# A ring of three PSUM banks for scores and turns, a reordered prologue, and values in query halves

## What was changed

Scores and turns share banks 4, 5 and 7 in one ring, in the order of the program; each waits until what stood in its bank three places earlier has been read. Turns still wait for the turn before them. The values of a key tile are computed in two halves of 256 queries, one in each step, and the copy out of a group comes one step later. In the prologue the second batch's x is loaded and normalised by itself, the maxima of group 0 are turned before the last product of the keys and the products of the values, the shift rows of group 0 are sent ahead of the last load of the group, of the constants and of the context's values, and the statistics of batches 2 and 3 come after the first 26 maxima.

```diff
-    if behind and s == 1:
+    if behind and s == 2:
         yield "copy_out", g - 1
...
-    if 2 <= c <= STEPS and c % 2 == 0:
-        yield "values", (s // 2 - 1) % KT
+    if 2 <= c <= STEPS + 1:
+        yield ("values0", "values1")[c % 2], (s // 2 - 1) % KT
...
-PROJECT_FROM = {2: 14, 3: 106}
+PROJECT_FROM = {2: 12, 3: 104}
...
+RING = (4, 5, 7)
+def ring_of():
+    score_at, turn_at, holds = {}, {1: 2}, {2: ("turn", 1)}
+    for c in range(STEPS + PERIOD):
+        for what, n in steps_at(c):
+            if what == "scores":
+                for j in range(2):
+                    score_at[2 * c + j + 1] = len(holds) + 2
+                    holds[len(holds) + 2] = ("score", 2 * c + j + 1)
+            elif what in SHARED:
+                turn_at[len(turn_at) + 1] = len(holds) + 2
+                holds[len(holds) + 2] = ("turn", len(turn_at))
+    return score_at, turn_at, holds
...
-        def scores_bank(c, j):
-            return bank(j if c > STEPS - LEAD and c % 2 else 4 + j)
-        MISC = bank(7)
+        def scores_bank(n):
+            return bank(RING[SCORE_AT[n] % len(RING)])
+        def misc(n):
+            return bank(RING[TURN_AT[n] % len(RING)])
...
             load_group(0, 2)
-            store_qk(1)
+            store_qk(1, (0,))
+            shifts.step()
+            shift_rows(0)
+            store_qk(1, (1,))
             load_group(0, 3)
...
-            for b in range(1, B):
-                load_ctx_v(b)
-            shifts.step()
-            shift_rows(0)
-            wait_stored(1)
...
+            dve.wait_ge(x1_in, 16)
+            norm_of(1)
...
             for u in range(LEAD):
                 row_max(u)
+            dve.wait_ge(x_in_s, 16)
+            others = range(2 * QT, B * QT)
+            link(moments(others, lambda t: x_sb[:, t, :]))
+            variance(others)
...
+            def wait_ring(at):
+                held, n = RING_HOLDS.get(at - len(RING), (None, 0))
+                if held == "score":
+                    pe.wait_ge(exp_done, n)
+                elif held == "turn":
+                    pe.wait_ge(misc_free, n)
+            def take_turn():
+                if turn.n:
                     pe.wait_ge(misc_free, turn.at())
                 turn.step()
+                wait_ring(TURN_AT[turn.n])
+                return misc(turn.n)
...
-            for m in range(4):
-                if m >= 2:
-                    pe.wait_ge(hi_done, 4 + m - 1)
+            for m in range(3):
+                if m == 2:
+                    pe.wait_ge(hi_done, 4 + 1)
                 product_qk(m, bank(4 + m % 2)).then_inc(qkv_ready, 1)
                 units(2)
-            for j in range(2):
-                product_v(j, bank(6 + j)).then_inc(qkv_ready, 1)
-                units(2 - j)
-            pe.wait_ge(v_out, 4)
-            turn_max(0, first=True)
+            units(2)
+            turn_max(0)
+            pe.wait_ge(hi_done, 4 + 2)
+            product_qk(3, bank(5)).then_inc(qkv_ready, 1)
+            units(3)
+            product_v(0, bank(6)).then_inc(qkv_ready, 1)
+            units(3)
+            pe.wait_ge(misc_free, 1)
+            product_v(1, bank(7)).then_inc(qkv_ready, 1)
             units(LEAD - unit.n)
...
-                                if c == STEPS - LEAD + 1 and j == 0:
-                                    pe.wait_ge(max_done, STEPS)
-                                elif c >= STEPS - LEAD + 2:
-                                    pe.wait_ge(exp_done, st.at(-3))
-                                elif 1 <= c <= STEPS - LEAD:
-                                    pe.wait_ge(exp_done, st.at(-1))
-                                pe.matmul(scores_bank(c, j), k6[rows, col, kt * P:(kt + 1) * P], q6[rows, col, :],
+                                st.step()
+                                wait_ring(SCORE_AT[st.n])
+                                pe.matmul(scores_bank(st.n), k6[rows, col, kt * P:(kt + 1) * P], q6[rows, col, :],
                                           start=True, stop=True).then_inc(st_ready, 1)
...
+                            at = slice(half * T // 2, (half + 1) * T // 2)
                             for hh in range(HG):
                                 slot = 2 * (hh % 2) + hh // 2
-                                mm = pe.matmul(bank(6)[hh * 2 * D:(hh + 1) * 2 * D, :],
-                                               v_ones[:, n, g % G * HG + hh, :], pexp[n % NP][:, slot, :],
-                                               start=(n == 0), stop=(n == KT - 1))
-                            mm.then_inc(pv_done, 1)
+                                mm = pe.matmul(bank(6)[hh * 2 * D:(hh + 1) * 2 * D, at],
+                                               v_ones[:, n, g % G * HG + hh, :], pexp[n % NP][:, slot, at],
+                                               start=(n == 0 and half == 0), stop=(n == KT - 1),
+                                               skip_group_check=True)
+                            if half == 1:
+                                mm.then_inc(pv_done, 1)
```

More of the change, by code:

```diff
@@ L96, in steps_at @@
         yield LAST_EARLY[c], B - 1
-PROJECT_FROM = {2: 14, 3: 106}
[L100 to L103, removed]
+PROJECT_FROM = {2: 12, 3: 104}
+PROJECT_AT = {0: ["ctx_load"], 3: ["ctx_cut"], 4: ["xn"], 5: ["ctx_store"], 12: ["xn_t0"], 14: ["xn_t1"], 16: ["prj_m0"],
+              18: ["prj_m1"], 19: ["lo_q"], 20: ["prj_m2"], 22: ["prj_m3"], 23: ["lo_k", "qk_store"], 24: ["prj_v0"],
+              26: ["prj_v1"]}
+FILL_AT, WEIGHTS_AT = 40, 150
 ROUTE_AT = {9: ["attn_t0"], 10: ["attn_t1"], 11: ["proj0"], 12: ["stats0"], 13: ["proj1"],
@@ L117 @@
           "prj_v0", "prj_v1")
+RING = (4, 5, 7)
[11 more added lines that the diff above has]
+    return score_at, turn_at, holds
+SCORE_AT, TURN_AT, RING_HOLDS = ring_of()
 class Tally:
@@ L253, in build @@
         chain_v, chain_p = sem("chain_v"), sem("chain_p")
-        x0_in = sem("x0_loaded")
+        x0_in, x1_in = sem("x0_loaded"), sem("x1_loaded")
         consts_in, x_in_s, w_in, vctx_in, ctxk_in = (sem(n) for n in (
@@ L327, in store_ctx, with store_qk @@
                         .then_inc(cparts_out, 16)
-            def store_qk(b):
-                for half, dram in enumerate((q_dram[b], k_dram[b, :, :, TC:NKEY])):
+            def store_qk(b, halves=(0, 1)):
+                for half in halves:
+                    dram = (q_dram[b], k_dram[b, :, :, TC:NKEY])[half]
                     at = slice(2 * half, 2 * half + 2)
@@ L434, in steps @@
                         elif what == "fill":
+                            for b in range(1, B):
+                                load_ctx_v(b)
                             for piece in range(4):
@@ L582, in _ @@
             cut_qk(1, 0)
-            cut_qk(1, 1)
             turn.step()
             cut_max()
[L587 to L590, removed]
+            cut_qk(1, 1)
             def add_bias(b):
                 rows = x_sb[:, b * QT:(b + 1) * QT, :]
+                if b == 0:
+                    pool.wait_ge(gates_done, 1)
+                    pool.wait_ge(consts_in, 4 * 16)
+                    pool.tensor_scalar(bias_row[:, :], bias_row[:, :], tanh_g[:, 1:2], None, ALU.mult)
+                    link(pool.tensor_scalar(b_row[:, :], b_row[:, :], tanh_g[:, 0:1], None, ALU.mult))
                 pool.wait_ge(xn_done, b + 1)
@@ L598, in normalise @@
             def normalise(b):
+                pool.wait_ge(norm_done, 2)
                 if b == 2:
@@ L630, in steps @@
                             pool.tensor_tensor(rows, rows, prj[:, half, :], ALU.add).then_inc(x1_added, 1)
-                        if what == "values":
+                        if what == "values0":
                             pv.step()
@@ L715, in _, with evict @@
             st, kt_n, turn, oc, rt, tmax = (Tally() for _ in range(6))
-            def evict(dst, scale=1.0, src=MISC):
+            def evict(dst, scale=1.0, rows=P, cols=512):
                 turn.step()
                 act.wait_ge(misc_ready, turn.at())
-                return act.activation(dst, src, ACT.Identity, scale=scale).then_inc(misc_free, 1)
+                return act.activation(dst, misc(turn.n)[0:rows, 0:cols], ACT.Identity, scale=scale).then_inc(misc_free, 1)
             def cut_high(n, k):
@@ L733, in turn_max @@
                 tmax.step()
-                evict(neg_m[:, :], -1.0, MISC[0:SLOTS_PER_GROUP, 0:P])
+                evict(neg_m[:, :], -1.0, SLOTS_PER_GROUP, P)
             def copy_xnT(k, src):
@@ L784, in _ @@
                 copy_qk(1, m, bank(4 + m % 2)).then_inc(hi_done, 1)
+                if m == 2:
+                    turn_max()
             for j in range(2):
@@ L803, in steps @@
                                 act.wait_ge(st_ready, st.at())
-                                act.activation(buf[:, 2 * pair + j, :], scores_bank(c, j), ACT.Exp).then_inc(exp_done, 1)
```

(96 more changed lines are left out.)

21 lines of the change are left out of this document (11 added, 10 removed).

## What the kernel has to compute

```python
def reference(x, ctx_2048, g_xattn, g_ffn, w_qkv, w_proj, b_proj, router_w, w1, w2, bias):
    # attention
    qkv = (x @ w_qkv.T).reshape(B, N, 3, H, D).transpose(2, 0, 3, 1, 4)
    ...
    k = jnp.concatenate([extra_k, k], axis=2)
    v = jnp.concatenate([extra_v, v], axis=2)
    attn = jnp.einsum('bhnd,bhmd->bhnm', q * scale, k).astype(jnp.float32)
    attn = jax.nn.softmax(attn, axis=-1).astype(dtype)
    out = jnp.einsum('bhnm,bhmd->bhnd', attn, v)
    out = out.transpose(0, 2, 1, 3).reshape(B, N, C)
    return out @ w_proj.T + b_proj
    # top level
    x = x + jnp.tanh(g_xattn[0]) * _L0_xattn_ref(_layernorm(x), ctx_2048, w_qkv, w_proj, b_proj)
    x = x + jnp.tanh(g_ffn[0]) * _L0_ffn_ref(_layernorm(x), router_w, w1, w2, bias)
```

## Baseline

| what | us |
|---|---|
| median of three runs | 782.41 |
| profiled execution, its own time | 776.62 |
| span of that execution | 774.9 |
| TensorE busy | 652.8 (84%) |
| VectorE busy | 472.4 (61%) |
| ScalarE busy | 441.0 (57%) |
| first score matmul begins | 71.40 |
| steady stretch 103 to 486, TensorE busy | 336.03 of 383 |
| the same, VectorE busy | 279.47 |
| the same, ScalarE busy | 252.84 |
| stretch 486 to 535 (no maxima any more), TensorE busy | 39.01 of 49 |

### One profiled run, no edit

One profiled execution on the slowest core, in us unless ns is written; L12 is line 12 of the kernel. 1 busy time (PEld: TensorE's weight loads), 2 busy tenths in 40 slices (PEclk: granted clock), 3 DMA queues, 4 the chain that ended last, 5 costly groups with the idle time before them and its releaser, 6 DMA issues.

```text
span 774.9 us, 10642 instructions
## 1 busy us (share of the span) xinstructions
PE 652.8 (84%) x3768; PEld 351.9 (45%) x3768; DVE 472.4 (61%) x750; ACT 441.0 (57%) x790; POOL 246.8 (32%) x286
## 2 busy tenths in 40 slices
PE   4887888888988868898888898976249999999994
PEld 2442232322333222343332343322139888999894
DVE  5677674478798834578888778601624654445640
ACT  1421675577767645576677776776206765556750
POOL 5240141111011751111171020521244545654443
PEclk9995899999999979999999999999559999999998
DMA  7696061683342461507334400103061553545222
GB/s 260 179 260 155 30 116 27 144 219 86 41 62 36 115 137 57 115 3 160 61 102 56 62 2 2 55 28 110 5 194 27 160 134 79 158 122 148 49 23 27
DMA packets 48548, 73.69 MB, mean 95 GB/s; under 512 B 6588, under 2 KB 31781, under 8 KB 48504
## 3 DMA queue, kind: packets, MB, share of 16 engines
q1 hardware_dynamic: 41784, 63.52, 33.8%
q0 software_dynamic: 6720, 9.61, 6.3%
HBM read 46.33 MB, written 27.36 MB: 95 GB/s over the span
## 4 chain that ended last, share of the span: by engine, by line
PE 64%; DVE 12%; ACT 9%; POOL 5%; issue 4%; DMA 2%; SPq 2%; POOLq 0%; DVEq 0%; ACTq 0%
PE ps L1314 15%; PE ps L1331 13%; PE ps L1472 12%; PE ps L1484 11%; DVE mx L962 6%; ACT pexp L804 6%; PE ps L1232 4%; PE ps L1238 2%; PE ps L1372 2%; POOL slot_rows L661 1%; PE ps L1363 1%; PE ps L1339 1%; PE ps L1196 1%; SPq L356 1%; POOL out L689 1%
## 5 line engine op out<-in xcount | busy, mean ns | idle before, releaser
L962 DVE TENSOR_REDUCE mx<-ps 128x1 f32<-128x1024 f32 x256 | 310.9, 1222 | 120.5 <-PE ps L1196 119.0
L804 ACT ACTIVATE pexp<-ps 128x512 f32<-128x512 f32 x512 | 278.1, 597 | 105.7 <-PE ps L1314 104.3
L1314 PE MATMUL ps<-q,k 50*128 50x512 f32 x512 | 210.8, 476 | 44.9 <-ACT pexp L804 41.1
L1196 PE MATMUL ps<-k,q 48*128 48x512 f32 x512 | 211.4, 480 | 7.6 <-DVE mx L962 6.5
L1314 PEld LDWEIGHTS ps<-q,k 50*128 50x128 f32 x512 | 83.5, 189 | 208.1 <-ACT pexp L804 176.1
L1331 PE MATMUL ps<-pexp,v_ones 128*32 128x512 f32 x1024 | 141.5, 625 | 8.7 <-ACT pexp L804 8.6
L1196 PEld LDWEIGHTS ps<-k,q 48*128 48x128 f32 x512 | 84.5, 192 | 23.4 <-DVE mx L962 20.4
L868 ACT ACTIVATE hid<-ps 128x512 f32<-128x512 f32 x64 | 38.3, 599 | 90.8 <-PE ps L1472 84.5
L1484 PE MATMUL ps<-w_hi,hid_hi 128*128 128x256 f32 x256 | 72.4, 283 | 0.0
L1484 PE MATMUL ps<-w_hi,hid_lo 128*128 128x256 f32 x256 | 71.9, 281 | 0.0
L1484 PE MATMUL ps<-w_lo,hid_hi 128*128 128x256 f32 x256 | 71.8, 281 | 0.0
(11 more groups left out here) (151 smaller groups left out, 702.5 us busy)
## 6 DMA issues: line engine op xcount, KB each, us to landing
w_raw<-w SPq DMA_DIRECT2D x16, 1024.0 KB, 7.3
k<-k_parts SPq DMA_DIRECT2D x90, 128.0 KB, 5.2
q<-q_parts SPq DMA_DIRECT2D x90, 64.0 KB, 5.0
slot_rows<-empty SPq DMA_DIRECT2D x4, 1036.0 KB, 11.5
xe<-slot_rows SPq DMA_DIRECT2D x7, 518.0 KB, 4.2
ctxk<-ctx_kT SPq DMA_DIRECT2D x4, 512.0 KB, 4.7
v_stash<-ctx_v SPq DMA_DIRECT2D x4, 512.0 KB, 8.7
k_parts<-ctx_hi SPq DMA_DIRECT2D x4, 512.0 KB, 5.2
```

The costliest lines, as they stand in the source:

```text
L804: act.activation(buf[:, 2 * pair + j, :], scores_bank(c, j), ACT.Exp).then_inc(exp_done, 1)
L962: dve.reduce_max(mx[:, u // SLOTS_PER_GROUP % 2, at:at + 1], bank(2 * (u % 2), 2).rearrange("p a t -> p (a t)"), AX_X).then_inc(max_done, 1)
L1196: mm = pe.matmul(bank(2 * (u % 2) + at), q6[rows, col, qt * P:(qt + 1) * P], k6[rows, col, at * 512:(at + 1) * 512], start=True, stop=True)
L1314: pe.matmul(scores_bank(c, j), k6[rows, col, kt * P:(kt + 1) * P], q6[rows, col, :], start=True, stop=True).then_inc(st_ready, 1)
```

## On the chip

Faster: a run takes 3.8% less time than it did.

The change is faster: 764.74 us (median of four runs, 758.25 to 771.07) beside 786.45 us of the kernel before (782.40 to 791.14). The ratio is 0.9624, with a 95% interval of 0.9526 to 0.9722. Ratios here leave out executions in a slower state, medians don't, and the profiled execution of the change, the longest at 771.07 us and a mean granted clock of 0.891, is one of these; the four that its ratio counts took 750.80 to 759.77 us and show 0.907 to 0.918.

A forecast was written before the change was run, and what follows sets the result against it. TensorE was taken to set the steady pace, standing still every second step for ScalarE's exponentials. Terms of -35 + 18 + 4 - 6 - 3 = -22 us gave 760 us, with a range of 738 to 778 us.

The forecast's parts named there:

- the forecast gave them 13 us: Steady steps, ring and halves together: 35 us less waiting, against 18 us of start-up and 4 us for held banks.
- The ring takes away the wait for the exponentials, 35 us: Score matmuls of odd steps: a third bank lets the next score start, removing 35 of 41.1 us idle on TensorE.
- the maxima's wait for VectorE, which the forecast took to stay just out of the way: Steady steps: maxima need 2.44 us of VectorE in a pair of steps, just below TensorE.
- Each half of the values pays the start-up anew, 0.14 us a tile, 18 us in all: Value matmuls: 1.00 us a tile against 0.86 us for two score passes; halving adds 18 us on TensorE over 128.
- Turns that hold a ring bank cost 4 us: Steady steps: scores wait 4 us for a bank that a turn holds until VectorE or ScalarE has read it.
- The prologue saves 6 us: End of prologue: shift rows issued first land about 8 us earlier, but VectorE's 26 maxima then bind, leaving 6 us.
- The tail saves 3 us, by the ring: Tail without maxima: the same ring gains perhaps 3 us.
- The strongest objection on record: Steady steps: halves cost 38 us, ring stalls behind VectorE's reductions 20 us, ending at 797 us; slower by over 1%: 0.10.

## Looking back

### Why the prediction was right in sum and wrong in its terms

The main cause of the measured outcome is the ring of three banks, the one part that by itself made the kernel faster. Alone, with the old prologue and whole tiles, it took 761.48 us beside 782.51 us (ratio 0.9822, 0.9689 to 0.9955), while the change took 764.74 us beside 786.45 us (0.9624, 0.9526 to 0.9722). All kernels with the ring, four experiments and the change, have intervals below 1; the two without it, halves alone (0.9961, 0.9882 to 1.0040) and prologue alone (1.0037, 0.9975 to 1.0100), do not. Only the change's lies beyond 2% as a whole. What the other parts add to it is not settled. With the old prologue, ring and halves took 760.72 us, like the ring alone; with the new prologue, the ring with whole tiles took 775.29 us (0.9862, 0.9771 to 0.9954), clearly more than the change. Halves and new prologue without the ring were not run.

The prediction was 760 us, a gain of 22 us; the medians differ by 21.7 us, and the ratio makes the gain some 30 us. That the sum came out is luck in part: ring and halves with the old prologue already gained 21.8 us (782.51 to 760.72), where the forecast gave them 13 us, and the 6 us of the prologue can't be seen. Term by term:

- *The ring takes away the wait for the exponentials, 35 us.* Right in kind. With the ring alone that wait fell from 41.1 to 12.7 us and the time by 21 us; with the whole change it is gone. The rest of its account was missing: with the ring alone the maxima's wait for VectorE, which the forecast took to stay just out of the way, grew from 6.5 to 17.1 us, while the values' wait for the exponentials fell from 8.6 to 0.9 us. Where no other work stands between, a pair of steps at the full clock takes 2.46 us in the change instead of 3.10. Of this 0.45 us is the idle wait; another 0.26 us are the two scores behind it, which took 0.49 and 0.43 us until the next matmuls began and now take 0.33 us each, a cost that idle time does not show. Over all 128 pairs, turns and stretches at the lower clock included, the mean is 3.60 us before, 3.42 us with the ring alone and 3.43 us with ring and halves and the old prologue.
- *Each half of the values pays the start-up anew, 0.14 us a tile, 18 us in all.* The size was right where a half stands in each step: 0.57 us each, 1.14 a tile against 1.00. The reason was wrong: two halves that follow each other took 1.00 us together and 761.98 us in all, like whole tiles with the ring, so that the cost goes with the second change from scores to values and back. That the number fits is luck: it was worked out from a score of 0.43 us, and with the 0.33 us of scores that follow each other closely the same working gives 1.00 - 2 x 0.33 = 0.34 us.
- *Missing altogether: the lower clock.* This is the step that failed: work at the full clock was summed, and the clock of before was carried over. Halves alone cut the wait to 4.1 us and a pair of steps to 2.74 us, and the time stayed at 779.90 us, with a mean of 3.60 us over all pairs. In the profiled executions TensorE was granted 0.892 of its clock instead of 0.939, which is about 168 us at 1.2 GHz instead of 95; the other runs of 768.92 to 779.92 us show 0.892 to 0.900, those of the kernel before beside them, of 774.38 to 785.45 us, 0.917 to 0.941. At 2.16 us instead of 1.23 a step, these 73 us give back some 31 us, an estimate. In the change's profiled execution, at 0.891, it is as much; its shorter ones, at 0.907 to 0.918, come to 123 to 141 us, within what executions of the kernel before show (91 to 140 us), so that the share of the clock in the change's time stays open.
- *Turns that hold a ring bank cost 4 us.* Borne out in size with whole tiles: with the ring alone the scores waited 4.3 us, in eight waits, for ScalarE to read a projection out of a bank of the ring. In the change's profile no score waits for a turn.
- *The prologue saves 6 us.* Wrong. Alone it took 785.88 us beside 782.51, and its interval (0.9975 to 1.0100) leaves no room for 6 us. Its shift rows are sent earlier, and the first score comes at 67.53 us instead of 71.43 us; but the statistics of two batches, moved behind the first 26 maxima, then keep VectorE from the next one, and TensorE waits 4.70 us. The forecast stopped at the 26 maxima and did not ask what VectorE does next.
- *The tail saves 3 us, by the ring.* From the last maximum to the last score it took 34.9 us in the change, 36.8 us with the ring alone and 36.0 us before: about 1 us, and not by the ring.

The strongest objection on record, halves at 0.3 us a tile and turns that stall the ring for 20 us, did not come: the first measured 0.14 us, the second 4.3 us with the ring alone.

On the clock, the Trainium skill (TensorE: Matmul & The Clock Gate, Part 1) says that the throttled level is the default and that activity releases it. In this case's trace activity alone did not release it: with ring and halves together TensorE was busy for 4.00 of 4.00 us in three rows running at a clock of 0.50.

### What to carry to other kernels

A wait that stands on TensorE can be taken away in two ways, by a further buffer or by putting other work into the gap. Here a third bank cut the scores' wait for the exponentials from 41.1 to 12.7 us and spread values cut it to 4.1 us, and of the two by themselves only the buffer made the kernel faster, so try the buffer by itself first. Follow, too, which wait grows as one shrinks. Beside each busy share read the granted clock of the same stretch: a share that rises while the clock falls is the same work done slower. Work that is moved off one path lands ahead of something else on its engine; look at what that engine does next and who waits for it.

### What the runs showed of the hardware that was not expected

- TensorE's clock fell and stayed low in a dense stream: in the kernel with ring and halves it went from 1.00 to 0.50 after 4 us with 3.71 us busy, and came back 16 us later. With the old prologue mean clocks group by how the values are placed: 0.892 to 0.900 in the runs of 768.92 to 779.92 us of halves alone and 0.892 to 0.898 in those of 756.84 to 762.16 us with the ring too, but 0.917 to 0.934 with both halves at once and 0.919 to 0.941 in the runs of 755.37 to 763.18 us with whole tiles and the ring. With the ring and the new prologue they don't: 0.907 to 0.918 with spread halves, 0.907 to 0.926 with whole tiles. Spread halves also leave TensorE the fewest pauses (from 400 to 450 us, at the full clock, it is busy for 49.73 us with the halves alone and for 46.19 us with the ring alone), so that order and pauses are not told apart, and why the clock falls was not found.
- Sixteen value matmuls of 256 columns took the same 1.00 us as eight of 512, so that twice the instructions took no longer where they follow each other.
